# Ranks from one scan and three products, and the register loads of the extra turns parted

## What was changed

1. `chosen` has the tile as its last axis. A scan along it (`filled`, reset by a zero in `go_on` at the start of each bin) counts for every partition the rows of the bin in the tiles so far. Three products replace nine: `before` times `chosen`, all ones times `filled`, and a diagonal of 2^18 times `chosen`, which lifts the chosen bin above all others. The slot is then the maximum over the bins, less 2^18; the multiplication that made `hrank` is gone.
2. `block_table(0)`, its sums and its words are spread over three steps in place of one.
3. On TensorE, VectorE and SyncE the two register loads of an extra turn are parted: on TensorE one stands before the second layer and one behind it, on VectorE one between the two sums and one behind them.
4. In the last turns VectorE normalises finished rows after its other work of the turn, not in alternation with it.

```diff
--- before.py
+++ after.py
@@ -44,6 +44,8 @@
 NB = len(PAIRS)
 BLK = P
 ROWS = NB * T
+MARK = float(1 << 18)
+assert ROWS <= MARK
 FIRST = NP - 2
 
 
@@ -213,6 +215,7 @@
         tmpT = sb("tmpT", [P, 2, SEQ // 2])
         before = sb("before", [P, P], BF16)
         allones = sb("allones", [P, P], BF16)
+        marks = sb("marks", [P, P], BF16)
 
         wall = sb("wall", [P, E, WROW])
         w2all = sb("w2all", [P, E, HB, P])
@@ -251,9 +254,10 @@
         rc = sb("rc", [P, 6, PT])
         w12 = sb("w12", [P, PT, 2])
         swap = sb("swap", [P, PT], I32)
-        chosen = [sb(f"chosen{i}", [P, PT + 1, NB], BF16) for i in range(2)]
+        chosen = [sb(f"chosen{i}", [P, NB, PT + 1], BF16) for i in range(2)]
+        filled = sb("filled", [P, NB, PT + 1], BF16)
+        go_on = sb("go_on", [P, NB, PT + 1])
         rank = sb("rank", [P, PT, NB])
-        hrank = sb("hrank", [P, PT, NB])
         carry = sb("carry", [P, 2, NB])
         slots = sb("slots", [P, PT])
         sidx = sb("sidx", [P, NT], U32)
...
@@ -348,15 +352,16 @@
         def word(eng, n):
             return eng.value_load(btab[0:1, n:n + 1], min_val=0, max_val=(ROWS - BLK) * E * E + E * E - 1)
 
-        def extra_words(eng, m):
-
-            return [eng.value_load(xtab[0:1, x:x + 1], min_val=0, max_val=REST * E) for x in (2 * (m - FULL), 2 * (m - FULL) + 1)]
-
-        def extra_slots(eng, words):
-            return [eng.snap((w >> 3) + FULL, min_val=FULL, max_val=NT) for w in words]
-
-        def extra_experts_of(eng, words):
-            return [eng.snap(w & (E - 1), min_val=0, max_val=E - 1) for w in words]
+        def extra_word(eng, m, k):
+
+            x = 2 * (m - FULL) + k
+            return eng.value_load(xtab[0:1, x:x + 1], min_val=0, max_val=REST * E)
+
+        def extra_slot(eng, w):
+            return eng.snap((w >> 3) + FULL, min_val=FULL, max_val=NT)
+
+        def extra_expert(eng, w):
+            return eng.snap(w & (E - 1), min_val=0, max_val=E - 1)
 
         def extras(m):
 
@@ -422,9 +427,10 @@
                 sp.dma_start(wb[m % DW][:, :, :], pairs_d[bass.ds(at & (E * E - 1), 1)]
                              .rearrange("o p k c -> (o p) k c")).then_inc(wb_in[m % DW], 16)
 
-            def fetch_extras(m, w):
+            def fetch_extras(m):
                 reused(sp, h_sb, 2 * (m - DW + 1))
-                for k, expert in enumerate(extra_experts_of(sp, w)):
+                for k in range(2):
+                    expert = extra_expert(sp, extra_word(sp, m, k))
                     sp.dma_start(wb[m % DW][:, k, :], experts_d[bass.ds(expert, 1)]
                                  .rearrange("o p c -> (o p) c")).then_inc(wb_in[m % DW], 16)
 
@@ -443,7 +449,7 @@
                 if m == FULL:
                     sp.wait_ge(table, 3)
                 if extras(m):
-                    fetch_extras(m, extra_words(sp, m))
+                    fetch_extras(m)
                     continue
                 at = word(sp, slot(m))
                 if m >= 4:
@@ -530,10 +536,10 @@
             def ranks(j):
                 pe.wait_ge(bins_sb, j + 1)
                 c = chosen[j % 2]
-                mm(ps_rank, before[:, :], c[:, :, :].rearrange("p t e -> p (t e)"), start=True, stop=False)
-                for t in range(PT):
-                    last = mm(ps_rank[:, (t + 1) * NB:(PT + 1) * NB].rearrange("p (t e) -> p t e", e=NB), allones[:, :],
-                              c[:, t, :].unsqueeze(1).to_broadcast([P, PT - t, NB]), start=False, stop=t == PT - 1)
+                ps = ps_rank.rearrange("p (t e) -> p t e", e=NB)
+                mm(ps, before[:, :], c[:, :, :].rearrange("p e t -> p t e"), start=True, stop=False)
+                mm(ps[:, 1:, :], allones[:, :], filled[:, :, 0:PT].rearrange("p e t -> p t e"), start=False, stop=False)
+                last = mm(ps[:, 0:PT, :], marks[:, :], c[:, :, 0:PT].rearrange("p e t -> p t e"), start=False, stop=True)
                 last.then_inc(rank_ps, 1)
 
             def turned_weights(j):
@@ -613,8 +619,8 @@
                         counts(table_of)
                     shared_first(2 * s + 1)
                     shared_second(2 * s)
-                    if table_of is not None:
-                        sums(table_of)
+                    if table_of == 1:
+                        sums(1)
                     if s == NG - 1:
                         bin_bounds()
                 if group(i, 3) is not None:
@@ -624,7 +630,9 @@
                 if s is not None:
                     shared_second(2 * s + 1)
                     if table_of is not None:
-                        words(table_of)
+                        words(1) if table_of else sums(0)
+                    if s == 2 * FIRST:
+                        words(0)
                 if group(i, 2) is not None:
                     turned_rows(i - 2)
 
@@ -681,6 +689,14 @@
                 return x1T[:, :].rearrange("p (s d) -> p s d", d=P)[:, bass.ds(at, 1), :].rearrange("p o d -> p (o d)")
 
             experts, columns = {}, {}
+
+            def look_up(m, k):
+
+                if extras(m):
+                    w = extra_word(pe, m, k)
+                    columns.setdefault(m, []).append(columns_of(extra_slot(pe, w)))
+                    experts.setdefault(m, []).append(extra_expert(pe, w))
+
             turn(0)
             for m in range(MB):
                 if m + 1 < FULL:
@@ -692,14 +708,12 @@
                     first_layer(m, [x1T[:, n * P:(n + 1) * P]] * 2)
                     at = word(pe, n)
                     experts[m] = [pe.snap(a & (E - 1), min_val=0, max_val=E - 1) for a in (at >> 3, at)]
-                if extras(m + 1):
-                    if m + 1 == FULL:
-                        pe.wait_ge(table, 3)
-                    w = extra_words(pe, m + 1)
-                    columns[m + 1] = [columns_of(at) for at in extra_slots(pe, w)]
-                    experts[m + 1] = extra_experts_of(pe, w)
+                if m + 1 == FULL:
+                    pe.wait_ge(table, 3)
+                look_up(m + 1, 0)
                 if m:
                     second_layer(m - 1, experts.pop(m - 1))
+                look_up(m + 1, 1)
             second_layer(MB - 1, experts.pop(MB - 1))
 
         @block.gpsimd
@@ -924,8 +938,11 @@
                 dve.tensor_scalar(skipd[:, :], ident, lam[:, 3:4], None, ALU.mult)
                 dve.tensor_copy(before[:, :], routing("before"))
                 dve.memset(allones[:, :], 1.0)
+                dve.tensor_scalar(marks[:, :], ident, MARK, None, ALU.mult)
+                dve.memset(go_on[:, :, 0:1], 0.0)
+                dve.memset(go_on[:, :, 1:], 1.0)
                 for v in range(2):
-                    dve.memset(chosen[v][:, PT, :], 0.0)
+                    dve.memset(chosen[v][:, :, PT], 0.0)
                 dve.memset(lgx[:, :, E + 1], 0.0)
                 dve.memset(w9[:, :, E], 1.0)
                 dve.tensor_copy(carry[:, 0, :], routing("start")).then_inc(set_dve, 1)
@@ -997,7 +1014,7 @@
                 return routed[0]
 
             keys = routing("key").unsqueeze(1).to_broadcast(per_e)
-            codes = routing("codes").unsqueeze(1).to_broadcast(per_bin)
+            codes = routing("codes").unsqueeze(2).to_broadcast([P, NB, PT])
 
             def over_e(a):
                 return a.unsqueeze(2).to_broadcast(per_e)
@@ -1048,8 +1065,12 @@
                 yield
                 dve.wait_ge(route, k)
                 reused(dve, rank_ps, j - 1)
-                TT(chosen[j % 2][:, 0:PT, :], codes, rc[:, 3, :].unsqueeze(2).to_broadcast(per_bin),
-                   ALU.is_equal).then_inc(bins_sb, 1)
+                k = chained(TT(chosen[j % 2][:, :, 0:PT], codes, rc[:, 3, :].unsqueeze(1).to_broadcast([P, NB, PT]), ALU.is_equal))
+                yield
+                dve.wait_ge(route, k)
+                dve.tensor_tensor_scan(filled[:, :, :].rearrange("p e t -> p (e t)"), go_on[:, :, :].rearrange("p e t -> p (e t)"),
+                                       chosen[j % 2][:, :, :].rearrange("p e t -> p (e t)"), 0.0,
+                                       op0=ALU.mult, op1=ALU.add).then_inc(bins_sb, 1)
                 yield
 
             def weigh(j):
...
@@ -1090,13 +1112,10 @@
                 TT(carry[:, 1 - j % 2, :], ps[:, PT, :], carry[:, j % 2, :], ALU.add).then_inc(rank_sb, 1)
                 yield
                 dve.wait_ge(rank_sb, j + 1)
-                TT(hrank[:, :, :], chosen[j % 2][:, 0:PT, :], rank[:, :, :], ALU.mult).then_inc(hrank_sb, 1)
-                yield
-                dve.wait_ge(hrank_sb, j + 1)
-                dve.reduce_sum(slots[:, :], hrank[:, :, :], AX).then_inc(slots_sb, 1)
+                dve.reduce_max(slots[:, :], rank[:, :, :], AX).then_inc(slots_sb, 1)
                 yield
                 dve.wait_ge(slots_sb, j + 1)
-                dve.tensor_copy(sidx[:, j * PT:(j + 1) * PT], slots[:, :]).then_inc(slot_sb, 1)
```

(55 more changed lines are left out.)

## The computation

```python
def ffn(flat):                                   # 8192 x 128
    probs = softmax(flat @ router_w + router_b)  # 8 experts
    topk_probs, topk_idx = top_k(probs, 2)
    weights = zeros.at[rows, topk_idx].add(topk_probs)
    shared = gelu(flat @ sw1 + sb1) @ sw2 + sb2  # 128 -> 256 -> 128
    h1 = gelu(einsum('td,edh->teh', flat, rw1) + rb1)
    expert_out = einsum('teh,ehd->ted', h1, rw2) + rb2
    return shared + einsum('ted,te->td', expert_out, weights)
x = layernorm(x + recurrence(x))
x = layernorm(x + ffn(x))
```

## Baseline

| | us |
|---|---|
| median of 3 runs | 380.89 (380.54 to 381.33) |
| the profiled execution | 378.28 |
| its span | 376.5 |
| TensorE matmul busy | 332.0 (88%) |
| VectorE busy | 257.1 (68%) |
| ScalarE busy | 194.5 (52%) |
| GpSimd busy | 213.5 (57%) |

### Profiler output for the unedited kernel

The page is one execution under the profiler, slowest core; times in us unless marked ns, Lnnn a source line. Parts: engine busy times, 40 slices in busy tenths (PEclk is TensorE's granted clock), DMA queues, the critical chain, the costliest instruction groups (busy, mean ns, idle before and its releaser), DMA issues.

```text
span 376.5 us, 9638 instructions
## 1 busy us (share of the span) xinstructions
PE 332.0 (88%) x2568; PEld 299.7 (80%) x2568; DVE 257.1 (68%) x998; ACT 194.5 (52%) x548; POOL 213.5 (57%) x235
## 2 busy tenths in 40 slices
PE   5899799999999999879899999999877799999910
PEld 3568678888888889768789999999767699998800
DVE  5988987989898999666566755665533236766740
ACT  2125266455564546655256777777544446565500
POOL 2021146576767676546563888787577604677770
PEclk9999999999999999999999999999999999999975
DMA  5959965222211111116758999986546546663110
GB/s 150 302 168 309 318 195 185 74 82 68 88 61 59 62 59 62 59 62 197 228 189 259 277 307 295 301 266 177 149 124 188 169 116 150 184 171 93 37 36 7
DMA packets 47366, 59.14 MB, mean 157 GB/s; under 512 B 6042, under 2 KB 35188, under 8 KB 47316
## 3 DMA queue, kind: packets, MB, share of 16 engines
q1 hardware_dynamic: 40532, 41.53, 39.0%
q0 software_dynamic: 6416, 16.88, 12.8%
q10 hardware_dynamic: 368, 0.13, 0.1%
HBM read 36.95 MB, written 21.56 MB: 155 GB/s over the span
## 4 chain that ended last, share of the span: by engine, by line
PE 62%; DVE 11%; issue 8%; POOL 5%; ACT 5%; DVEq 4%; DMA 1%; POOLq 0%; ACTq 0%
PE bank L677 13%; PE bank L653 10%; PE bank L569 7%; PE bank L556 5%; PE bank L486 3%; PE bank L570 3%; PE bank L487 3%; PE bank L501 3%; PE bank L526 3%; PE bank L502 3%; DVEq L349 3%; POOL rstdb L759 3%; ACT hid L872 2%; POOL out_dram L763 2%; PE bank L477 2%
## 5 line engine op out<-in xcount | busy, mean ns | idle before, releaser
L872 ACT ACTIVATE hid<-bank,wb 128x128 f32<-128x128 f32 x312 | 89.0, 368 | 49.7 <-PE bank L653 46.1
L677 PE MATMUL bank<-w2all,hid 128*128 x624 | 85.7, 280 | 10.4 <-ACT hid L872 8.2
L677 PEld LDWEIGHTS bank<-w2all,hid 128*128 128x128 f32 x624 | 75.8, 191 | 15.6 <-issue 14.9
L743 POOL DMA_INDIRECT slot_rows<-pay,sidx x64 | 67.5, 1054 | 32.5 <-issue 16.2
L653 PE MATMUL bank<-x1T,wb 128*128 128x128 f32 (+1 forms) x624 | 82.5, 275 | 0.3 <-ACT x1T L861 0.3
L653 PEld LDWEIGHTS bank<-x1T,wb 128*128 128x128 f32 x624 | 75.9, 192 | 0.5 <-issue 0.5
L763 POOL DMA_INDIRECT out_dram<-pay x64 | 63.5, 992 | 19.3 <-issue 15.4
L734 POOL TENSOR_TENSOR rstd<-ve,half 128x4 f32<-128x4 f32 x16 | 17.6, 1099 | 62.1 <-DVE nm L989 62.1
L1307 DVE SCALAR_TENSOR_TENSOR pay<-bank,pay 128x128 f32<-128x128 f32 (+1 forms) x78 | 27.3, 350 | 34.6 <-PE bank L677 30.7
L1313 DVE SCALAR_TENSOR_TENSOR pay<-bank,pay 128x128 f32<-128x128 f32 (+1 forms) x78 | 26.4, 338 | 26.7 <-issue 25.6
L569 PE MATMUL bank<-s,hsb 128*128 128x128 f32 x256 | 41.0, 282 | 1.9 <-ACT hsb L825 1.5
(11 more groups left out here) (200 smaller groups left out, 549.6 us busy)
## 6 DMA issues: line engine op xcount, KB each, us to landing
wb<-pair_weights SPq DMA_DIRECT2D x64, 258.0 KB, 3.5
pay<-slot_rows SPq DMA_DIRECT2D x37, 136.0 KB, 3.5
xg<-in_L_attn_u_dram SPq DMA_DIRECT2D x16, 256.0 KB, 4.0
wb<-expert_weights SPq DMA_DIRECT2D x28, 129.0 KB, 2.2
pair_weights<-wall SPq DMA_DIRECT2D x2, 903.0 KB, 7.1
pair_weights<-wall SPq DMA_DIRECT2D x2, 774.0 KB, 11.0
pair_weights<-wall SPq DMA_DIRECT2D x2, 645.0 KB, 9.1
pair_weights<-wall SPq DMA_DIRECT2D x2, 516.0 KB, 8.3
```

The lines of the kernel that those rows point to most:

```text
L677: last = mm(ps_y[v][:, k * P:(k + 1) * P], hid[v][:, k, b, :], w, start=b == 0, stop=b == HB - 1)
L743: pool.indirect_dma_start(rows_d, bass.IndirectOffsetOnAxis(ap=sidx[:, t:t + 1], axis=0), row(t).bitcast(I32), None).then_inc(scattered if ...
L872: last = act.activation(hid[v][:, k, b, :], ps_h[v][k][:, b * P:(b + 1) * P], ACT.Gelu, bias=wb[m % DW][:, k, HID + b:HID + b + 1])
```

## A guess before measuring

TensorE was taken to set the time up to about 141 us, except around ranks; the main term was the extra turns. Gains of 0 + 1.5 + 5 + 0.3 = 6.8 us took 380.9 to 374.1 us, range 369.5 to 378.5.

## On the chip

Run time went up by 1.2%.

| | before | after |
|---|---|---|
| median | 381.11 us (380.54 to 382.09, 4 runs) | 385.81 us (385.26 to 386.66, 4 runs) |
| ratio after to before | | 1.0123, 95% interval 1.0092 to 1.0153 |
| span of the profiled execution | 376.5 us | 384.4 us |
| first matmul of stage two | 193.3 us | 203.9 us |
| from there to the end | 183.2 us | 180.5 us |

The kernel became slower by 1.2%. Between the two profiles stage one lost 10.6 us and stage two gained 2.7 us. That is 7.9 us together where the medians differ by 4.7 us, mainly because the profiled execution of before (378.3 us) was 2.8 us faster than its median.

What follows compares the result with a forecast made beforehand.

Steps and rivals of the forecast that it cites:

- 0 for the new ranks: Ranks of each pair in stage one: shorter products' saving eaten up by a stall behind the new scan, no gain.
- the block table in parts: First block table spread over later steps: removes TensorE's 1.67 us wait in a step with little else, 1.5 us gained.
- parting the register loads of the extra turns: Extra turns of 2.70 us: half the load work hides behind eight matmuls, 0.35 us from each of 14 turns, 5 us.
- the order at the end: Last turns: normalising finished rows after the other chains, perhaps 0.3 us gained.
- 0.3 us a pair off: Products of ranks on TensorE: 1,260 columns become 700, estimated to save 0.3 us for each of eight pairs.
- a stall of about 0.3 us: Ahead of the products of ranks: a 0.63 us scan against VectorE's 0.35 us in hand, eating up the products' saving.
- TensorE as busy without a gap up to 141 us: Stage limit up to about 141 us: TensorE sets the time, except around the ranks of a pair.
- The prediction's own counter-case: Sequencer's whole work sets 2.70 us per extra turn, scan stalls eight pairs by 0.63 us: 386 us; slower overall 0.06.

## Afterwards

### Why the prediction was wrong

The prediction was 374.1 us, in a range of 369.5 to 378.5 us, from four terms: 0 for the new ranks, 1.5 us for the block table in parts, 5 us for parting the register loads of the extra turns, 0.3 us for the order at the end. Measured: 385.8 us after 381.1 us.

**The step that failed is the term of 0 for the ranks.** It is the main cause of the result: with the old ranks alone put back, the changed kernel takes 376.6 us, 9.2 us less. Between the profiles of these two kernels stage two begins 10.1 us later with the new ranks: 1.2 us of it arise ahead of the first pair's ranks, 1.0 us from there to the second's, 5.8 us from the second's to the sixth's, 2.4 us from there to the eighth's; 0.3 us is won back after that. Three things make it up.

1. *The products were priced by their columns.* 1,260 columns become 700, so the prediction took 0.3 us a pair off (and had the nine products at 0.7 us, where TensorE is held for 0.56 us). But the products now read `chosen` and `filled` across their storage order, a step of 9 elements of two bytes, and a product of 224 columns holds TensorE for 0.41 us, where the same product read in storage order holds it for 0.11 us. A pair, 20.18 us before, lasts 21.11 us. With the same three products reading in storage order they hold TensorE for 0.34 us and a pair lasts 20.19 us, though the scan is still there, and the median is 382.6 us, 3.2 us less. The Trainium skill, SBUF — State Buffer, Specifications (TRN2), speaks of lines of 16 bytes, with a penalty for accesses that each cross to a new line; by that rule a step of 18 bytes pays on every element, and the trace agrees, with 0.41 us against 0.11 us. The term missed 0.9 us for each pair of the steady part, in place of its gain of 0.3 us.

2. *The scan ahead of the products.* Its size was right: the prediction had VectorE 0.35 us ahead of TensorE, a scan of 0.63 us and a stall of about 0.3 us. With the scan alone added to the old ranks a pair grows by 0.35 us. With three products in order the saved matmul time covers this, also as predicted. But the prediction read TensorE as busy without a gap up to 141 us, with VectorE 0.35 us ahead at the ranks of every pair, and the profile of before has TensorE waiting 1.98 us for the first bins. There the scan is not covered: with it TensorE waits 2.69 us. The prediction had no term for this wait, nor for what it does to the clock. The scan alone, added to the old ranks, costs 3.8 us (380.4 us against 376.6 us).

3. *The granted clock.* The prediction had no term for it; in the profile of before TensorE runs at 2.4 GHz in all of stage one from 20 us on. In the profile after the change the clock falls to 1.2 GHz four times in stage one, each time 1.4 to 2.7 us behind the start of a pair's ranks: the first pair's, for which TensorE had waited 2.7 us, the third's (1.67 us lost), the sixth's and the seventh's. It is not the short wait of 0.17 us ahead of the ranks that brings the fall behind the third pair: with the same wait and the products in order, or with the old products behind a scan and a wait of 0.16 to 0.21 us, the profiles show no fall from the second ranks to the sixth, while all three profiled kernels with the slow products show one. Behind which pair differs: with only the order of the last turns undone, which leaves stage one as it is, the fall comes behind the fourth pair and none comes between the sixth and the eighth. The stretch from the sixth to the eighth then takes 30.51 us in place of 32.55 us, so the two falls there cost 2.0 us.

   With the products in order and TensorE kept busy in two of its waits, the clock is 1.00 from 40 to 180 us, and the stretch from the first ranks to the second takes 19.8 us. With the same scan and the waits left empty, and the old products, it takes 22.85 us, of which 0.35 us is the longer pair, so the fall cost at most 2.7 us. Against the profile of before, which takes 20.83 us there at 1.00, with a wait of 0.85 us that the filled kernel does not have, it cost 1.7 us. The Trainium skill, TensorE: Matmul & The Clock Gate, What's actually happening, says that the clock is gated by how busy the engine has been; the trace agrees, with 1.00 from 40 to 60 us when the wait is filled and 0.83 with a wait of 2.69 us.

The terms are not sharply parted: the kernel with its products in order (382.6 us) and the old ranks with only the scan added (380.4 us) differ by 2.2 us, though the first has less to multiply. The clock is the likely reason. In the profile of the first, taken of its longest run, the clock is 0.83 from 150 to 180 us, behind waits of 1.86 and 0.99 us, and from the sixth ranks to stage two it takes 50.9 us; with the scan alone the clock is 1.00 there and it takes 46.1 us, and with the products in order and the waits filled 1.00 and 46.9 us. The filling also lowered the median to 380.3 us, though it set the first ranks back by 2.3 us. And of the ten runs with the products in order one took 377.55 us at a mean granted clock of 0.976, the others 380.6 to 383.9 us at 0.958 to 0.969. The old ranks take 376.6 us at 0.976: at the same mean clock the two kernels are 0.9 us apart, and most of the 6.0 us between their medians goes with the clock.

**The register loads**, predicted at 5 us, gave 1.0 us: with both loads back between the layers the kernel takes 386.8 us. This was the largest term of the sum, and the second step that failed. The place of the loads was judged from one gap of 0.83 us in TensorE's weight loads, and 0.35 us was taken off each of 14 turns. The gap shrank to 0.20 us, but 0.46 us came up ahead of the other layer. The 13 extra turns from the first layer of the first to that of the last take 34.5 us before, 34.8 us after the change and 34.9 us with the loads put back: parting them gave these turns next to nothing. Most of the 1.0 us is one turn behind them (1.79 us in place of 2.55 us), in which TensorE no longer waits for VectorE. The prediction's own counter-case, that the sequencer's work for a whole turn sets its length, fits these numbers, but stood only in the sentence on the other side. That its figure of 386 us is near the 385.8 us measured is luck: it charged the scan with 0.63 us in each of eight pairs, and the scan was measured at 0.35 us a pair.

**The block table in parts**, predicted at 1.5 us, gave nothing in stage one. From the sixth ranks to stage two it takes 46.2 us before and 46.1 us with all parts but the new ranks. TensorE's wait of 1.67 us is gone from one step and two of 0.76 and 0.77 us show behind it: the sixth to seventh ranks went from 18.2 to 16.1 us, the seventh to eighth from 12.2 to 14.1 us. It was taken off the sum without asking what ends the next step. There was no run without this part alone.

**The order of the last turns**, predicted at 0.3 us, gave 2.2 us: in alternation the kernel takes 388.0 us. From 330 us on VectorE waits 3.7 us for GpSimd's root, where in alternation it waits 6.2 us.

What stays open: with the old ranks the three other parts bring 4.7 us (376.6 us against 381.4 us), and undone singly two of them account for 2.2 and 1.0 us; the other 1.5 us have no cause shown. The profile of before is not its usual run: it was taken at 378.3 us with a mean granted clock of 0.981. Of the 19 runs of that kernel in the last comparison two took 378.1 and 378.3 us at 0.981 and 0.980, the other 17 took 380.4 to 382.3 us at 0.965 to 0.973. So the usual run before the change has falls of the clock too, which the profile that the prediction read does not show; where they lie no trace shows.

### What to carry to other kernels

Price a product by how its moving operand lies in memory, not by its columns alone: here an axis was moved to please a scan and the other reader paid, while turning the layout of the result instead cost nothing that was seen. Where an engine waits already, a longer wait ahead of it costs more than its length once it brings TensorE's clock down, so a profile at full clock does not say how near the fall is. Compare the profiled execution with the median first: here it was 2.8 us faster, and its clock was not the usual one. A gap in an engine that issues register work may only move: take the length of a turn over all such turns, not from one, and compare it with the sum of its parts before taking the gap off.

### What the runs showed of the hardware

- A bfloat16 product of 224 columns whose moving operand is read with a step of 18 bytes held TensorE for 0.41 us; with the operand in storage order (8 of each 9 elements) 0.11 us. VectorE's read of the same result from PSUM at a step of 9 float32 took 0.38 us, as in the other layout.
- A float32 product of 252 columns is two instructions, 24 for twelve products, and 5.35 us in all: 0.45 us for one.
- The clock fell behind 1.98 us of waiting in one kernel's profile (the changed kernel with the old ranks, 0.91 from 40 to 60 us) and not in that of before (1.00), which has the same wait of 1.98 us. What decides between them no run here shows. Such a fall cost 1.67 us behind the third pair, and 1.7 to 2.7 us behind the first pair with the scan ahead of the old products.
- The clock also fell without a long wait, 2.1 to 2.3 us behind the start of a group of three products at a step of 18 bytes with 0.17 us of waiting ahead: once between the second ranks and the sixth in each of three profiles, and in none of the five profiles without such products.
- The mean granted clock and the time of one kernel move together from run to run: 377.55 us at 0.976 and 382.5 us at 0.962 with the products in order, 378.1 us at 0.981 and 381.2 us at 0.973 before the change.
